# One wide edge comparison per batch, five accumulators in the graph attention, another slot order in the attention, expert answers in slot order

## What was changed

Six edits: the four comparisons of a batch in the sum passes become one; the graph attention adds to five separate accumulators, without a drain between the additions, and adds them up at the end; the attention's phases stand in a different order with other lags; in the expert layer with one expert for each node the answers are stored by slot (SyncE, plain DMA), and `combine` fetches each node's row with indirect loads; routing keeps each node's slot number; sizes follow.

```diff
 
             def choose(q, j):
                 reuse(dve, summed, q, j, 4, NB)
-                for k in range(K):
-                    ins = v.tensor_scalar(pick[:, j % 4, k, :], core.col[:, 0:TP], records[:, bass.ds(q * K + k, 1), 1], None, ALU.is_equal)
-                ins.then_inc(picked, 1)
+                v.tensor_tensor(pick[:, j % 4, :, :], core.col[:, 0:TP].unsqueeze(1).broadcast_to([128, K, TP]),
+                                records[:, bass.ds(q * K, K), 1:2].broadcast_to([128, K, TP]), ALU.is_equal).then_inc(picked, 1)
 
             numbers = GroupNumbers(nc, edge_group, mybir.EngineType.DVE, K, 1)
...
     def __init__(self, core, sb, experts, top):
         self.experts, self.top, self.tiles = experts, top, expert_tiles(experts, top)
         self.spare_row = top * N
-        self.answer_rows = top * N + 128 * self.tiles
+        self.answer_rows = (0 if top == 1 else top * N) + 128 * self.tiles
         self.source_i, self.target_i = sb("source_i", [128, self.tiles], I32), sb("target_i", [128, self.tiles], I32)
         self.expert_i = sb("expert_i", [1, self.tiles + 8], I32)
         self.gate = sb("gate", [TP, top, NT])
+        self.in_slot_order = top == 1
+        if self.in_slot_order:
+            self.place_i = sb("place_i", [128, NT], I32)
 
 
 def route(core, name, scores, to, of_softmax, room):
...
             v.tensor_reduce(pos[:], rank[:].rearrange("p e j -> p j e"), AX_X, ALU.add)
             dve.drain()
             v.tensor_copy(pos_i[:], pos[:])
+            if to.in_slot_order:
+                v.memset(to.place_i[:], 0)
+                dve.drain()
+                v.tensor_copy(to.place_i[0:TP, :], pos[:])
             dve.drain()
             v.tensor_scalar(half_i[:], pos_i[:], 127, None, ALU.bitwise_and)
             v.tensor_scalar(pos_i[:], pos_i[:], 7, None, ALU.arith_shift_right)
...
         rows_turned, rows_moved, weights_copied, hidden_made, hidden_done, out_made, answers_done = (
             sem(n) for n in ("rows_turned", "rows_moved", "weights_copied", "hidden_made", "hidden_done", "out_made", "answers_done"))
         gathered = [core.software_dma_semaphore(f"{name}_gathered{b}") for b in range(NB)]
-        stored = [core.software_dma_semaphore(f"{name}_stored{b}") for b in range(NB)]
+        stored = [sem(f"stored{b}") if to.in_slot_order else core.software_dma_semaphore(f"{name}_stored{b}") for b in range(NB)]
         block = c.enter_context(nc.Block())
 
         @block.gpsimd
...
             for s in range(MT):
                 if s + NB < MT:
                     gather(s + NB)
-                store(s)
-            for j in range(NB):
-                pool.wait_ge(stored[j], 16 * (MT // NB))
+                if not to.in_slot_order:
+                    store(s)
+            if not to.in_slot_order:
+                for j in range(NB):
+                    pool.wait_ge(stored[j], 16 * (MT // NB))
+
+        @block.sync
+        def _(sp):
+            def keep(s, j):
+                sp.wait_ge(answers_done, s + 1)
+                sp.dma_start(answers[bass.ds(s * 128, 128), :], answer_s[:, j, :]).then_inc(stored[j], 16)
+
+            if to.in_slot_order:
+                run_slots(sp, MT, NB, [(0, keep)])
+                for j in range(NB):
+                    sp.wait_ge(stored[j], 16 * (MT // NB))
 
         @block.tensor
         def _(pe):
...
 
     nc, top = core.nc, to.top
     with ExitStack() as c:
-        answer = c.enter_context(nc.sbuf_tensor(f"{name}_answer", [TP, top, NT, D], F32))
-        landed = [[c.enter_context(nc.semaphore(f"{name}_landed{k}_{i}")) for i in range(NT // U)] for k in range(top)]
+        answer = c.enter_context(nc.sbuf_tensor(f"{name}_answer", [128, top, NT, D], F32))
+        landed = [[core.software_dma_semaphore(f"{name}_landed{k}_{i}") if to.in_slot_order
+                   else c.enter_context(nc.semaphore(f"{name}_landed{k}_{i}")) for i in range(NT // U)] for k in range(top)]
         block = c.enter_context(nc.Block())
+
+        @block.gpsimd
+        def _(pool):
+            if to.in_slot_order:
+                for t in range(NT):
+                    nc.gpsimd.indirect_dma_start(
+                        out=answer[:, 0, t, :], out_offset=None, in_=answers,
+                        in_offset=bass.IndirectOffsetOnAxis(ap=to.place_i[:, t:t + 1].bitcast(U32), axis=0)).then_inc(landed[0][t // U], 16)
 
         @block.sync
         def _(sp):
-            for i in range(NT // U):
+            for i in range(0 if to.in_slot_order else NT // U):
                 for k in range(top):
                     first = k * N + i * U * TP
-                    for mine, rows in in_parts(answer[:, k, i * U:(i + 1) * U, :], across(answers[first:first + U * TP, :])):
+                    for mine, rows in in_parts(answer[0:TP, k, i * U:(i + 1) * U, :], across(answers[first:first + U * TP, :])):
                         sp.dma_start(mine, rows).then_inc(landed[k][i], 16)
 
         @block.vector
         def _(dve):
             for i in range(NT // U):
                 for k in range(top):
-                    dve.wait_ge(landed[k][i], 32)
+                    dve.wait_ge(landed[k][i], 16 * U if to.in_slot_order else 32)
                     for t in range(i * U, (i + 1) * U):
                         mine = core.x[:, t, :]
                         if top == 1:
-                            nc.vector.tensor_tensor(mine, mine, answer[:, k, t, :], ALU.add)
+                            nc.vector.tensor_tensor(mine, mine, answer[0:TP, k, t, :], ALU.add)
                         else:
-                            nc.vector.scalar_tensor_tensor(mine, answer[:, k, t, :], to.gate[:, k, t:t + 1], mine, ALU.mult, ALU.add)
+                            nc.vector.scalar_tensor_tensor(mine, answer[0:TP, k, t, :], to.gate[:, k, t:t + 1], mine, ALU.mult, ALU.add)
                     dve.drain()
...
                                                start=False, stop=False, skip_group_check=True)
                     ins.then_inc(keys_used, 1)
 
-                run_slots(pe, NT, U, [(3, totals), (1, products)])
+                run_slots(pe, NT, U, [(0, products), (2, totals)])
 
             @block.scalar
             def _(act):
...
                     act.wait_ge(below_made, t + 1)
                     nc.scalar.activation(exp_s[:, j, :], below_s[:, j, :], ACT.Exp).then_inc(exp_made, 1)
 
-                run_slots(act, NT, U, ([(2, exp)] if feature else []) + [(0, stage)])
+                run_slots(act, NT, U, [(0, stage)] + ([(1, exp)] if feature else []))
 
             @block.vector
             def _(dve):
...
                     v.scalar_tensor_tensor(kv_s[:, j, 0:D], kv_s[:, j, 0:D], 0.0, exp_s[:, j, :], ALU.max, ALU.add)
                     dve.drain().then_inc(keys_done, 1)
 
-                run_slots(dve, NT, U, ([(2, join)] if feature else []) + [(1, take)])
+                run_slots(dve, NT, U, [(0, take)] + ([(1, join)] if feature else []))
                 dve.wait_ge(keys_used, NT)
                 scale = 1.0 / N if norm == "length" else 1.0
                 for h in range(KC):
...
                         ins = nc.tensor.matmul(out_p[0:TP, j % 2, 0:D], mixed_t[:, j, h, :], wo[:, h, :], start=h == 0, stop=h == KC - 1)
                     ins.then_inc(out_made, 1)
 
-                run_slots(pe, NT, U, [(5, output), (4, turn), (2, mix), (0, queries)])
+                run_slots(pe, NT, U, [(0, queries), (1, mix), (2, turn), (3, output)])
 
             def half(tile, j, h):
                 return tile[:, j % 2, h * TP:(h + 1) * TP]
...
                         else:
                             ins = nc.scalar.activation(target[:, j, h, :], half(q_p, j, h), ACT.Identity, bias=bq[:, h:h + 1])
                     ins.then_inc(high_made if feature else queries_done, 1)
-
-                def exp(t, j):
-                    act.wait_ge(q_split, t + 1)
-                    nc.scalar.activation(low[:, j, :, :], low[:, j, :, :], ACT.Exp).then_inc(exp_made, 1)
+                    if feature:
+                        act.wait_ge(q_split, t + 1)
+                        nc.scalar.activation(low[:, j, :, :], low[:, j, :, :], ACT.Exp).then_inc(exp_made, 1)
 
                 def move(t, j):
                     act.wait_ge(turned_made, t + 1)
...
                     nc.scalar.copy(mixed_t[:, j, :, :], turned_p[:, j % 2, 0:2 * TP].rearrange("p (h n) -> p h n", h=KC)
                                    ).then_inc(turned_moved, 1)
 
-                run_slots(act, NT, U, [(4, move)] + ([(1, exp)] if feature else []) + [(0, split)])
+                run_slots(act, NT, U, [(0, split), (2, move)])
 
             @block.vector
             def _(dve):
...
                     v.tensor_tensor(mine, mine, out_p[0:TP, j % 2, 0:D].unsqueeze(1), ALU.add)
                     dve.drain().then_inc(out_added, 1)
 
-                run_slots(dve, NT, U, [(5, add), (3, share_out)] + ([(2, join), (0, below)] if feature else []))
```

(11 more changed lines are left out.)

## The program it belongs to

```python
# layer 0, edge sums with two weights; layers 1 and 3 sum rows over edges alike
def _spmm(row, col, val, h, n_nodes):
    return jax.ops.segment_sum(val[:, None] * h[col], row, num_segments=n_nodes)
m = jax.ops.segment_sum(xt[src], dst, num_segments=n) * Binv[:, None]          # layer 3, twice,
out = jax.ops.segment_sum(m[dst], src, num_segments=n) * Dinv[:, None]         # each in two passes
# linear attention of layers 0 (with _feature_map = elu + 1) and 1
q = _feature_map(q)
k = _feature_map(k)
kv = jnp.einsum('blhd,blhe->bhde', k, v)
qkv = jnp.einsum('blhd,bhde->blhe', q, kv)
out = qkv / normalizer[..., None]
# layer 1: one expert of 32 for each node
w1t = jnp.take(W1, idx, axis=0)
h = jax.nn.relu(jnp.einsum('nd,ndh->nh', xf, w1t) + jnp.take(b1, idx, axis=0))
out = jax.nn.relu(jnp.einsum('nh,nhd->nd', h, jnp.take(W2, idx, axis=0)) + jnp.take(b2, idx, axis=0))
# layer 2: attention of a second graph (32768 edges), 16 channels and 4 heads
msg = h[src] * alpha[:, :, None]
agg = jax.ops.segment_sum(msg, dst, num_segments=M)
```

## Where the time went without the edit

| what | before |
|---|---|
| median of 3 runs | 8749.92 us (8748.47 to 8749.94) |
| profiled execution | 8754.34 us, span 8752.5 us |
| busy PE / DVE / ACT / POOL | 5279.4 / 4610.2 / 2016.9 / 4306.5 us |
| mean granted TensorE clock | 0.752 |
| layer 0 sum pass, first gather to last | from 940.7 us to about 1567 us |
| first sum pass of layer 3, first gather to last | 5951.7 to 6472.8 us |
| layer 1 experts, first gather to last scatter | 3102.9 to 3302.7 us |
| layer 1 `combine`, first load issue to last addition | 3314.8 to 3331.1 us |
| graph attention sums, first to last product | 5157.4 to 5585.8 us |

### Its profile

The page is one execution under the profiler, slowest core; times in us unless marked ns, Lnnn a source line. Parts: engine busy times, 40 slices in busy tenths (PEclk is TensorE's granted clock), DMA queues, the critical chain, the costliest instruction groups (busy, mean ns, idle before and its releaser), DMA issues. The chain is left out here.

```text
span 8752.5 us, 112798 instructions
## 1 busy us (share of the span) xinstructions
PE 5279.4 (60%) x23041; PEld 3707.5 (42%) x23042; DVE 4610.2 (53%) x12578; ACT 2016.9 (23%) x5790; POOL 4306.5 (49%) x4372
## 2 busy tenths in 40 slices
PE   2726677456787764787675644475555556656545
PEld 0104322346455532776464433363333334434434
DVE  8963566643664334777523543435545555555553
ACT  1002455233443212443334411130000000000012
POOL 4765566013673342664243720046767747767404
PEclk6967899768777856998786555596767777877758
DMA  0111233022332222222001000023343333433313
GB/s 11 4 22 26 69 89 88 8 81 80 104 104 60 55 61 67 84 83 59 4 12 21 9 3 0 32 82 98 105 101 105 105 84 104 99 100 103 77 44 108
DMA packets 324038, 558.10 MB, mean 64 GB/s; under 512 B 116962, under 2 KB 211684, under 8 KB 323428
## 3 DMA queue, kind: packets, MB, share of 16 engines
q0 software_dynamic: 190848, 444.00, 19.3%
q1 hardware_dynamic: 132964, 111.71, 4.7%
HBM read 483.88 MB, written 69.69 MB: 63 GB/s over the span
## 5 line engine op out<-in xcount | busy, mean ns | idle before, releaser
L495 PE MATMUL l_edges_psum<-l_edges_rows,l_edges_pick 128*125 128x256 f32 (+1 forms) x4160 | 1479.4, 517 | 974.3 <-DVE l_edges_pick L511 402.7
L495 PEld LDWEIGHTS l_edges_psum<-l_edges_rows,l_edges_pick 128*125 128x125 f32 x4160 | 1010.1, 254 | 1361.0 <-issue 706.2
L521 DVE TENSOR_TENSOR l_conv_sums<-l_conv_sums,l_edges_psum 125x257 f32 (+1 forms) x1664 | 701.2, 421 | 856.6 <-issue 520.3
L462 POOL DMA_INDIRECT l_edges_rows<-l_rows,l_edges_index x832 | 790.9, 951 | 505.1 <-issue 239.6
L462 POOL DMA_INDIRECT l_edges_rows<-l_table_edges,l_edges_index x832 | 793.2, 953 | 360.0 <-issue 242.0
L521 DVE TENSOR_TENSOR l_sums<-l_sums,l_edges_psum 125x512 f32 (+1 forms) x832 | 460.0, 553 | 376.1 <-issue 315.2
L199 POOL DMA_INDIRECT src_groups_record_slots<-src_groups_rec_s,src_groups_slot_s x400 | 518.3, 1296 | 217.8 <-issue 115.4
L2024 POOL DMA_INDIRECT l_edges_rows<-l_messages,l_edges_index x416 | 398.1, 957 | 333.9 <-PE l_edges_turned_p L2070 145.5
L495 PE MATMUL l_edges_psum<-l_edges_scaled,l_edges_pick 128*125 128x512 f32 x832 | 433.8, 677 | 188.0 <-DVE l_edges_pick L511 180.9
L462 POOL DMA_INDIRECT l_edges_rows<-l_table_nodes,l_edges_index x416 | 395.6, 951 | 216.7 <-issue 121.3
L462 POOL DMA_INDIRECT l_edges_rows<-l_table_mid,l_edges_index x416 | 396.1, 952 | 215.5 <-issue 122.5
(11 more groups left out here) (980 smaller groups left out, 10785.6 us busy)
## 6 DMA issues: line engine op xcount, KB each, us to landing
l_edges_rows<-l_rows,l_edges_index POOLq DMA_INDIRECT x832, 2.7
l_edges_rows<-l_table_edges,l_edges_index POOLq DMA_INDIRECT x832, 2.8
l0f_e_w<-in_L_ffn_W SPq DMA_DIRECT2D x16, 512.0 KB, 9.9
l_edges_rows<-l_messages,l_edges_index POOLq DMA_INDIRECT x416, 2.7
l_edges_rows<-l_table_nodes,l_edges_index POOLq DMA_INDIRECT x416, 2.8
l_edges_rows<-l_table_mid,l_edges_index POOLq DMA_INDIRECT x416, 2.8
src_groups_record_slots<-src_groups_rec_s,src_groups_slot_s POOLq DMA_INDIRECT x400, 2.6
l_rows<-l_norm_out_s SPq DMA_DIRECT2D x50, 112.0 KB
```

The costliest lines, as they stand in the source:

```text
L462: nc.gpsimd.indirect_dma_start(out=rows[:, q % NB, t % K, 0:D], out_offset=None, in_=table, in_offset=bass.IndirectOffsetOnAxis(ap=index[: ...
L495: ins = nc.tensor.matmul(psum[0:TP, j % NP, k, 0:W], pick[:, j % 4, k, :], source, start=True, stop=True)
L521: v.tensor_tensor(total, total, psum[0:TP, j % NP, k, 0:W].unsqueeze(1), ALU.add)
```

## Measured

The kernel now needs 1.1% less time.

The changed kernel took 8643.3 us (median of 4 runs, 8632.45 to 8688.89) against 8749.93 us: the medians lie 106.6 us apart, and the ratio of the means is 0.9889, 95% interval 0.9862 to 0.9916. A later set of runs gave 0.9882 (0.9865 to 0.9899). The profiled execution took 8648.44 us.

A forecast was written before the change was run, and what follows sets the result against it. The large stages touched were taken as bound elsewhere, the sum passes mostly by GpSimd's gathers (at least 520 us per pass of 416). Terms -25 - 8 + 5 - 32 + 20 + 3 = -37 gave 8713 us, range 8670 to 8765.

The forecast's parts named there:

- the attention's new order gives chains of similar length, +3 us: Layer 0 attention loop: new order shortens lags, but a slot's split, exponential and join chain similarly; +3 us, uncertain by 15.
- a falling clock: Strongest way to slower: layer 0's 25 attention slots each grow 2 us, experts don't speed up; about 8790 us; slower 0.12.
- The weighted pass of layer 0: Layer 0's sum pass, closed by VectorE: four comparisons become one, saving 0.2 or 0.3 us in 104 batches; -25 us.
- The passes of layers 1 and 3 sit at GpSimd's floor: Sum passes of layers 1 and 3: 416 gathers take at least 520 us whatever VectorE does.
- part of -8: Sum passes other than layer 0's weighted one: short waits and tails give perhaps -8 us in all.
- -32 and +20 us: Layer 1 experts: TensorE's 35.1 us wait for gathered rows goes, -32; `combine`'s 25 indirect loads replace a 16 us stage, +20.
- Graph attention: Graph attention sums: additions run in TensorE's shadow, so dropping drains gains nothing; clearing and adding five accumulators costs +5 us.

## Looking back

### Why the prediction missed the size

The forecast was a gain of 37 us, to 8713 us, with a range from 8670 to 8765 us. The kernel took 8643.3 us, a gain of about 106 us. The direction was right; the size was not, and the time fell below the range. The gain has three causes. The largest is the single wide comparison for each batch of four edge tiles: with the four narrow ones put back the kernel was some 50 us slower. Answers of the experts stored in slot order earned 25 to 30 us: with the scattered answers put back the kernel was some 30 us slower by its ratio and 24.5 us by its stages. The attention's new phase order earned some 21 us by the whole kernel's time with the old order put back. Each of these differences is uncertain by 20 to 30 us, and the last one least resembles the stages: in the first profile of the changed kernel attention is 52.5 us shorter (-47 in layer 0, -5.5 in layer 1), in the later one -37 and -5.6 us. The comparison's stages give -38 and -33 us in two passes, +21 us in two others and -7 us in the rest.

**The step that failed most: "the attention's new order gives chains of similar length, +3 us".** Layer 0's attention measured -47 us (-37 us in the later profile). In its query loop TensorE waits, in each of 25 tiles, for the join, VectorE's last operation on the queries, before it can make the next product, the mix. Two things were wrong. First, the forecast counted with the clock of the trace before, a mean grant of 0.61 between 800 and 860 us, so mostly 1.2 GHz; it named a falling clock as a way to a slower kernel and left a rising one out. In the old order TensorE waited 1.9 to 2.8 us for the join of each tile but the first; in the new one it waited 1.5 to 1.9 us, and the grant between 800 and 860 us was 1.00, all at 2.4 GHz. With the old order and four products of zeros per tile that TensorE ran while it waited, the grant was 1.00 too and the loop took 129.9 us in place of 149.7: the clock is worth at least 20 us. Second, the chain is shorter by some 0.7 us per tile at equal clock (4.39 against 5.13 us from one mix to the next), which is most of the other 20 us (129.9 to 109.6). In the old order VectorE did the addition and the sharing of older tiles before the join that TensorE waited for; in the new one the join comes ahead of both, and sharing falls in the time of TensorE's next products. The Trainium skill, "TensorE: Matmul & The Clock Gate", section "What's actually happening", describes two states of the clock, 1.2 and 2.4 GHz, and has activity release the higher one; the run with the products of zeros agrees with it.

**The weighted pass of layer 0: right in mechanism, too small.** The sum of edge rows with two weights was forecast as bound by VectorE's loop and 25 us shorter, from 0.2 or 0.3 us in each of 104 batches; it got 38 us shorter. The term left out what follows the comparison in the queue. In every second batch VectorE's queue then reads eight tile numbers: there the step from comparison to addition fell by 0.5 to 0.6 us, elsewhere by 0.2 us, 0.4 us on average. That the reads could begin earlier behind one instruction than behind four is the likely reason; the trace doesn't show the reads.

**"The passes of layers 1 and 3 sit at GpSimd's floor": true of four of five, and the floor moved.** The floor is the time of 416 gathers one behind the other. The last pass of layer 3, with the attention's rows beside it, was not at the floor: its gathers took 539.7 us against 521 elsewhere, and VectorE went on for 46 us after the last of them. Both came down (to 527.1 and 25.9 us), which is 33 us where the forecast had part of -8. The forecast read GpSimd's waits ahead of its gathers, and the tail behind the last gather is in none of them. In the other direction, the gathers of the four passes at the floor took 8 to 11 us longer, which is 21 us in the first convolution; in the pass of layer 1 a shorter tail made up for it. A gather that begins while the wide comparison runs is held up until the comparison ends: in the second pass of the first convolution such gathers took up to 1.45 us, the others 0.95 us, and the delays add up to 13 us. With four narrow comparisons, of scalars or of two tensors, the gathers took 0.95 us on average, and those of a pass at the floor 520 to 523 us. The forecast took GpSimd's rate as independent of VectorE.

**Experts of layer 1: the stage was right, the combination cost half of what was forecast.** The forecast was -32 and +20 us; measured were -35.0 and +9.9 us. The 25 indirect loads did take 31 us (1.25 us each), but they begin 2.5 us after the experts' end, whereas before there were 11 us between the last scatter's end and the first load.

**Graph attention: right within 4 us.** The forecast was that dropping the drains of the additions gains nothing and five accumulators cost 5 us; the stage measured +1.3 us. Additions ran in the shadow of TensorE's products before and do so now: five take 0.75 us in place of 1.55 us, and the next comparison waits correspondingly longer for TensorE's products (92.6 us in 52 waits, before 54.7 us). The clearing took 2.1 us and the five final additions 3.7 us; from the first product to the last the stage was 3 us shorter (425.6 against 428.8 us), and no run tells what of that the drains earned.

So the sum of the forecast would have been -38 - 52.5 + 21 - 39.5 - 25 + 1 = -133 us with every term at its size in the first profile (the -39.5 is the last pass of layer 3 and the -7 us of two others). The span fell by 105.9 us, as other stages were 27 us longer or began later, most of them outside the change.

### What to carry to other kernels

Where TensorE waits a part of each turn of a loop, cost the loop at both of its clocks: a reordering that packs its work closer can also win the full clock, and a few products of zeros in the wait show quickly what the clock alone is worth. Count a saving on a queue at the instruction that comes next in it, which may be a slow read of register values that could not start earlier. A pass is at the floor of its gathers only if nothing is left to do when the last one lands, so look at the tail as well as at the waits; and making one VectorE instruction of four can slow GpSimd's work beside it, so compare what the engine at the floor does with its beginning before and behind that instruction.

### What the runs showed of the hardware

- A comparison of 128x500 of two SBUF operands in one VectorE instruction (0.68 us) held up GpSimd's indirect gathers that began behind it: all 231 gathers of the changed kernel that began at least 0.05 us after such a comparison and over 0.15 us before its end ended 0.81 to 0.83 us after the comparison, the slowest after 1.45 us. In the second pass of the first convolution, 63 gathers beside which a comparison began later took 0.946 us, as did those with none. In four pieces of 128x125 it lengthened the gathers beside it by 0.015 us on average. Beside additions of 0.69 us that read one operand from PSUM, 192 gathers took 0.945 us on average.
- TensorE's grant in one and the same loop differs between executions: 1.00 between 800 and 860 us in the first profile of the changed kernel, 0.91 in the second, with 11 us between the two lengths of the loop. The kernel with the filled loop, at 1.00 there, had a spread of 4 us over four runs, against 25 and 56 us for the changed one; that the filling is the cause isn't shown.
